# The eight experts of the first feed-forward layer as six blocks of 128 hidden rows

## The edit

The hidden rows of the eight experts, 8 x 96 = 768, are laid one after another and cut into six blocks of 128. All weights are loaded at once: gate and up weights side by side into one tile, the down weights into the free `w0`, those of an expert that crosses a block border in two pieces. Each block has its up products, SiLU and multiply. The token weights now go on the hidden rows instead of on the outputs: the selected probabilities are copied four times side by side ahead of the transposes, so that they come out four times over 128 rows; per block one product, 32 rows deep, with a 0/1 matrix gives each hidden row its group's weight for all 512 tokens. ScalarE copies that to SBUF and VectorE multiplies it in. The down products of all blocks accumulate in two PSUM banks, and VectorE adds each bank to `x` once. The `merge` load becomes four loads, and the constants grow by 248 columns.

```diff
-        "group": np.ones((P, 1)) * np.arange(G)[None, :],
+        "group": np.concatenate([(((p // 32 + 4 * k) * P + f) // I0) for k in range(2)], 1),
...
             def l0_ffn():   # SyncE
-                for k in range(NB):
-                    load(k, k)
-                with sp.Fori(0, G // NB - 1) as i:
-                    for k in range(NB):
-                        n = i * NB + k
-                        sp.wait_ge(e_down, n + 1)
-                        load(n + NB, k)
+                sp.wait_ge(out0_projected, 2)
+                for n in range(G):
+                    e = sp.value_load(dom[0:1, n:n + 1], min_val=0, max_val=E0 - 1)
+                    sp.dma_start(wfu[:, :, :, n * I0:(n + 1) * I0], a["gu0"][bass.ds(e, 1), :, :, :, :].rearrange("n p c u i -> p (n c) u i"))\
+                      .then_inc(f_loaded, 16)
+                    for b, row, first, rows in pieces(n):
+                        sp.dma_start(wfd[row:row + rows, b, :], a["dn0"][bass.ds(e, 1), first:first + rows, :].rearrange("n p f -> p (n f)"))\
+                          .then_inc(f_loaded, 16)
...
-            sp.dma_start(merge_i[:], a["merge"]).then_inc(router_loaded, 16)
+            for q in range(P // E0):
+                sp.dma_start(merge_i[q * E0:(q + 1) * E0, :], a["merge"]).then_inc(router_loaded, 16)
...
             def l0_ffn():   # TensorE
+                def up_rows(b):
+                    if b >= 3:
+                        pe.wait_ge(f_mixed, b - 2)
+                    for u in range(2):
+                        for c in range(DC):
+                            mm = pe.matmul(bank[2 * (b % 3) + u], wfu[:, c, u, b * P:(b + 1) * P], xnT[:, c, :],
+                                           start=(c == 0), stop=(c == DC - 1))
+                    mm.then_inc(e_projected, 1)
+
+                def down_rows(b):
+                    pe.wait_ge(hid_ready, b + 1)
+                    for t in range(TT):
+                        mm = pe.matmul(bank[6 + t // 2][:, (t % 2) * D:(t % 2 + 1) * D], hid0[b][:, tokens(t)], wfd[:, b, :],
+                                       start=(b == 0 and t % 2 == 0), stop=(b == NF - 1), skip_group_check=True)
+                        if t == 1:
+                            mm.then_inc(e_half_down, 1)
+                    mm.then_inc(e_down, 1)
+
+                pe.wait_ge(f_loaded, 16 * (G + sum(len(pieces(n)) for n in range(G))))
+                up_rows(0)
+                up_rows(1)
+                up_rows(2)
+                pe.wait_ge(sel_ready, 1)
+                for t in range(TT):
+                    mm = pe.transpose(bank[6][:, t * P:(t + 1) * P], pr4[:, t, :, :].rearrange("p r e -> p (r e)"), ident)
+                mm.then_inc(sel_turned, 1)
+                pe.wait_ge(selT_ready, 1)
+                for k in range(NF // 2):
+                    if k:
+                        pe.wait_ge(w_copied, 2 * k)
+                    for b in (2 * k, 2 * k + 1):
+                        own = slice(b % 4 * E0, (b % 4 + 1) * E0)
+                        mm = pe.matmul(bank[6 + b % 2], onehot[own, b // 4, :], selT[own, :], start=True, stop=True)
+                    mm.then_inc(w_summed, 1)
+                    up_rows(3 + k)
+                pe.wait_ge(w_copied, NF)
+                for b in range(NF):
+                    down_rows(b)
...
             def l0_ffn():   # VectorE
+                def mix_rows(b):
+                    v.wait_ge(silu_ready, b + 1)
+                    v.tensor_tensor(hid0[b], hid0[b], bank[2 * (b % 3) + 1], ALU.mult).then_inc(f_mixed, 1)
+
+                def weigh_rows(b):
+                    v.wait_ge(f_mixed, b + 1)
+                    v.wait_ge(w_copied, b + 1)
+                    v.tensor_tensor(hid0[b], hid0[b], w_rows[b], ALU.mult).then_inc(hid_ready, 1)
...
+                for h in range(2):
+                    own = slice(2 * h, 2 * h + 2)
+                    v.wait_ge((e_half_down, e_down)[h], NF)
+                    v.tensor_tensor(x[:, own, :], x[:, own, :], bank[6 + h].rearrange("p (t f) -> p t f", t=2), ALU.add)\
+                     .then_inc(e_added, (1, NF - 1)[h])
```

More of the change, by code:

```diff
@@ L411, in build @@
         NB = 4
-        wgu = [sb(f"wgu{k}", [P, DC, 2, P]) for k in range(NB)]
-        wdn = [sb(f"wdn{k}", [P, D]) for k in range(NB)]
+        ffn_w = sb("ffn_w", [P, NB * (2 * DC * P + D)])
+        wgu = [ffn_w[:, k * 2 * DC * P:(k + 1) * 2 * DC * P].rearrange("p (c u i) -> p c u i", c=DC, u=2) for k in range(NB)]
+        wdn = [ffn_w[:, NB * 2 * DC * P + k * D:NB * 2 * DC * P + (k + 1) * D] for k in range(NB)]
+        NF = G * I0 // P
+        wfu = ffn_w[:, 0:DC * 2 * G * I0].rearrange("p (c u i) -> p c u i", c=DC, u=2)
+        wfd = w0[:].rearrange("p w c d -> p (w c d)")[:, 0:NF * D].rearrange("p (b d) -> p b d", b=NF)
+        w_rows = [q[:].rearrange(r, p=P)[:, k * T:(k + 1) * T] for q, r in
+                  ((gate, "p t f -> p (t f)"), (scratch, "p t f -> p (t f)"), (o0T, "p c q -> p (c q)")) for k in range(2)]
+        hid0 = [kaT[:, 0, :], kaT[:, 1, :], qaT[:, 0, :], qaT[:, 1, :]] + [pa[:, k, :, :].rearrange("p t k -> p (t k)") for k in range(2)]
         hid = [kaT[:, 0, :], kaT[:, 1, :], qaT[:, 0, :], qaT[:, 1, :]]
@@ L417, in build @@
         bias1 = sb("bias1", [P, E1])
-        merge_i = sb("merge_i", [E0, 1], I32)
-        merge_f = sb("merge_f", [E0, 1])
-        onehot = sb("onehot", [E0, G])
+        merge_i = sb("merge_i", [P, 1], I32)
+        merge_f = sb("merge_f", [P, 1])
+        onehot = sb("onehot", [P, 2, P])
         dom = sb("dom", [1, G], I32)
@@ L426, in build @@
         rmax = sb("rmax", [P, TT])
-        selT = sb("selT", [E0, T])
+        pr4 = sb("pr4", [P, TT, P // E0, E0])
+        selT = sb("selT", [P, T])
         we = sb("we", [P, TT, NX])
@@ L437, in build @@
         w_summed = sem("w_summed")
+        f_loaded = sem("f_loaded")
+        w_copied = sem("w_copied")
+        f_mixed = sem("f_mixed")
         e_projected = sem("e_projected")
@@ L456, in tokens, with pieces @@
             return slice(i * P, (i + 1) * P)
-        N1 = G if 3 in stages else 0
+        N1 = NF if 3 in stages else 0
+        def pieces(e):
+            at = [e * I0, (e + 1) * I0]
+            if at[0] // P != (at[1] - 1) // P:
+                at.insert(1, at[1] // P * P)
+            return [(lo // P, lo % P, lo - e * I0, hi - lo) for lo, hi in zip(at, at[1:])]
         R1 = 1 if 3 in stages else 0
@@ L525, in l0_ffn @@
             def l0_ffn():
-                def load(n, k):
-                    e = sp.value_load(dom[0:1, bass.ds(n, 1)], min_val=0, max_val=E0 - 1)
-                    load_expert(a["gu0"], a["dn0"], I0, e, k)
-                for k in range(NB):
-                    load(k, k)
-                with sp.Fori(0, G // NB - 1) as i:
-                    for k in range(NB):
-                        n = i * NB + k
-                        sp.wait_ge(e_down, n + 1)
-                        load(n + NB, k)
+                sp.wait_ge(out0_projected, 2)
[6 more added lines that the diff above has]
+                          .then_inc(f_loaded, 16)
             def l1_xattn():
@@ L575, in l1_ffn @@
             def l1_ffn():
+                sp.wait_ge(e_down, NF)
                 for k in range(NB):
-                    if N1:
-                        sp.wait_ge(e_down, N1 - NB + k + 1)
                     load_expert(a["gu1"], a["dn1"], I1, k, k)
@@ L597, in _ @@
             if 3 in stages:
-                sp.wait_ge(router_loaded, 80)
+                sp.wait_ge(router_loaded, 128)
                 l0_ffn()
@@ L864, in l0_ffn @@
             def l0_ffn():
-                pe.wait_ge(router_loaded, 80)
+                pe.wait_ge(router_loaded, 128)
                 router(0, wr0, E0)
-                def weigh():
-                    pe.wait_ge(sel_ready, 1)
-                    for t in range(TT):
[L871 to L875, removed]
+                def up_rows(b):
[6 more added lines that the diff above has]
+                    mm.then_inc(e_projected, 1)
@@ L876, in weigh @@
                     mm.then_inc(w_summed, 1)
-                    pe.wait_ge(we_ready, 1)
-                experts(0, 0, G, I0, False, weigh)
+                    up_rows(3 + k)
+                pe.wait_ge(w_copied, NF)
+                for b in range(NF):
+                    down_rows(b)
             def l1_ffn():
-                pe.wait_ge(router_loaded, 80)
+                pe.wait_ge(router_loaded, 128)
                 router(1, wr1, E1)
-                experts(N1, N1 // NB, E1, I1, True, lambda: pe.wait_ge(we_ready, R1 + 1))
+                experts(N1, 0, E1, I1, True, lambda: pe.wait_ge(we_ready, 1))
@@ L1276, in router, with l0_ffn @@
                 act.activation(pr[:, :, 0:ne], pr[:, :, 0:ne], ACT.Exp).then_inc(r_exped, 1)
+            def l0_ffn():
+                for b in range(NF):
+                    act.wait_ge(e_projected, b + 1)
```

(39 more changed lines are left out.)

## The computation

```python
probs = softmax(x @ gate_weight.T)
top_val, top_idx = top_k(probs, 8)
top_val = top_val / sum(top_val)
w_tg = einsum('tk,tkg->tg', top_val, one_hot(merge_groups[top_idx], 8))
gu, dn = gate_up_proj[dominant_experts], down_proj[dominant_experts]
gate, up = split(einsum('th,goh->tgo', x, gu), 2)
y = einsum('tgi,ghi->tgh', silu(gate) * up, dn)
out = einsum('tg,tgh->th', w_tg, y)
```

## Baseline

| | before |
| --- | --- |
| median of 3 runs | 982.38 us (981.01 to 982.81) |
| profiled execution, its own time | 978.53 us |
| its span | 976.7 us |
| TensorE busy | 902.9 us, 92% of the span |
| share of the chain that ended last: PE / ACT / DVE / DMA | 84% / 5% / 4% / 3% |
| third sublayer, first expert product to end of last down product | 329.1 to 377.5 us |

### One profiled run, no edit

The page is one execution under the profiler, slowest core; times in us unless marked ns, Lnnn a source line. Parts: engine busy times, 40 slices in busy tenths (PEclk is TensorE's granted clock), DMA queues, the critical chain, the costliest instruction groups (busy, mean ns, idle before and its releaser), DMA issues.

```text
span 976.7 us, 27999 instructions
## 1 busy us (share of the span) xinstructions
PE 902.9 (92%) x11588; PEld 604.6 (62%) x11588; DVE 404.9 (41%) x902; ACT 442.6 (45%) x822; POOL 34.5 (4%) x56
## 2 busy tenths in 40 slices
PE   6899987999999799699999999999999996769997
PEld 4778874776677454366656666656666664555554
DVE  3676664544454544323323232323232322544444
ACT  2777771322232113366555656555565664432110
POOL 0111100000000000000000000000000000300000
PEclk9999997999999799799999999999999998798999
DMA  3222240111130041223233331323332313001321
GB/s 120 63 65 62 64 134 2 44 43 67 62 92 0 1 124 37 51 43 74 63 72 72 71 73 39 77 64 77 67 78 50 71 21 106 1 1 36 94 64 38
DMA packets 57658, 58.16 MB, mean 60 GB/s; under 512 B 13156, under 2 KB 53604, under 8 KB 56420
## 3 DMA queue, kind: packets, MB, share of 16 engines
q1 hardware_dynamic: 57572, 56.87, 22.6%
HBM read 41.81 MB, written 0.52 MB: 43 GB/s over the span
## 4 chain that ended last, share of the span: by engine, by line
PE 84%; ACT 5%; DVE 4%; DMA 3%; issue 2%; SPq 1%; DVEq 0%; POOL 0%; POOLq 0%
PE banks L959 11%; PE banks L906 9%; PE banks L827 9%; PE banks L927 8%; PE banks L974 8%; PE banks L773 6%; PE banks L834 5%; PE banks L810 3%; PE banks L791 3%; ACT wa L1322 3%; PE banks L725 2%; PE banks L669 2%; PE banks L678 2%; DMA qaT<-r_heads 2%; PE banks L803 2%
## 5 line engine op out<-in xcount | busy, mean ns | idle before, releaser
L1322 ACT ACTIVATE wa<-banks 128x1024 f32<-128x1024 f32 x192 | 186.1, 1021 | 135.6 <-PE banks L959 135.2
L959 PE MATMUL banks<-q1bd,k1n 32*128 32x256 f32 (+1 forms) x1664 | 120.6, 404 | 10.6 <-ACT wa L1322 6.0
L927 PE MATMUL banks<-w,big 128*32 128x256 f32 x1664 | 109.7, 383 | 0.0
L906 PE MATMUL banks<-big,w 128*32 128x384 f32 (+1 forms) x1024 | 103.5, 524 | 0.0
L974 PE MATMUL banks<-wa,big 128*32 128x128 f32 x3072 | 101.5, 273 | 0.0
L974 PEld LDWEIGHTS banks<-wa,big 128*32 128x32 f32 x3072 | 87.5, 110 | 15.3 <-issue 1.0
L959 PEld LDWEIGHTS banks<-q1bd,k1n 32*128 32x128 f32 (+1 forms) x1664 | 74.9, 182 | 35.2 <-ACT wa L1322 14.1
L827 PE MATMUL banks<-xnT,wgu 128*128 128x512 f32 (+1 forms) x200 | 91.9, 614 | 0.0
L927 PEld LDWEIGHTS banks<-w,big 128*32 128x32 f32 x1664 | 50.2, 110 | 59.1 <-issue 39.6
L1694 DVE COPY big<-banks 128x256 f32<-128x256 f32 x100 | 42.4, 424 | 101.8 <-PE banks L927 101.1
L827 PEld LDWEIGHTS banks<-xnT,wgu 128*128 128x128 f32 (+1 forms) x200 | 37.6, 189 | 46.1 <-issue 45.5
(11 more groups left out here) (250 smaller groups left out, 1229.4 us busy)
## 6 DMA issues: line engine op xcount, KB each, us to landing
big<-in_ctxT SPq DMA_DIRECT2D x24, 384.0 KB, 4.6
qaT<-r_heads SPq DMA_DIRECT2D x96, 96.0 KB, 3.0
wa<-in_wa SPq DMA_DIRECT2D x8, 1024.0 KB, 5.0
wgu<-in_gu SPq DMA_DIRECT2D x17, 256.0 KB, 2.7
big<-in_ctxT SPq DMA_DIRECT2D x8, 512.0 KB, 4.2
qaT<-r_heads SPq DMA_DIRECT2D x32, 128.0 KB, 3.9
ctx_k<-in_ctxT SPq DMA_DIRECT2D x27, 128.0 KB, 2.0
ctx_v<-in_ctxT SPq DMA_DIRECT2D x26, 128.0 KB, 2.0
```

The source lines that it names most:

```text
L906: mm = pe.matmul(key_bank(n, m)[own, 0:w], w1[:, 1, c, m * P + q * QR:m * P + (q + 1) * QR], ctxc[j][:, :, c, :], start=(c == 0), stop=(c ...
L927: mm = pe.matmul(value_bank(b, t)[own], ctxc[j][:, t - CHUNK[j], c, own], w1[:, 2, c, :], start=(c == 0), stop=(c == DC - 1), skip_group_c ...
L959: mm = pe.matmul(bank[4 + q][0:keys, m * 256:(m + 1) * 256], k1n[j % 2][own, m, o:o + keys], q1bd[u][own, m, :, :].rearrange("p h q -> p ( ...
L1322: act.activation(p1_half(t, m)[0:keys, :], pair[2 + m][0:keys, :], ACT.Exp, scale=HD1 ** -0.5).then_inc(p1_ready, 1)
```

## Timing with the edit

Run time went down by 1.0%.

The kernel takes 973.05 us (median of 4 runs, 971.56 to 973.58) against 982.6 us before (4 runs, 981.01 to 984.72): a ratio of 0.990, 95% interval 0.9869 to 0.9931. It is faster, by 9.6 us of the medians.

A forecast was written before the change was run, and what follows sets the result against it. TensorE was taken to bound the stretch; 10.3 - 4.1 + 1.2 + 1.0 = 8.4 us gained in the stage, less 0.5 us at the start, net about 7.9 us, gave 974.4 us, range 971.2 to 977.2.

The forecast's parts named there:

- Two blocks' worth of up and down steps go: Third sublayer's expert products on TensorE: two experts fewer save 2 x 5.16 = 10.3 us, as matmuls cost by columns.
- The six products with the 0/1 matrix: Token weights, third sublayer: 12 instructions of 512 columns, 5.2 us, replace eight small ones of 1.07 us: 4.1 us more.
- The gap ahead of the first down step goes: Third sublayer: the wait for the weights' copy and first multiply ahead of the down steps goes, saving 1.2 us.
- Of the 1.9 us that a low clock cost the first down pair, half comes back: Third sublayer's first down pair, 5.38 us at clock 0.83: about half of the 1.9 us excess stays, through the copy wait.
- VectorE's last adds hide, and the loads are there in time: End of the stage: VectorE's two late adds hide under the next sublayer's first projections; loads finish before 329 us.
- The larger constants cost 0.5 us at the start and nothing else: Kernel start: 127 KB more constants queue ahead of the load ending the first wait, 0.5 us; three further loads hide.
- The strongest way to a slower kernel: Copy wait halves TensorE's clock through 0/1-matrix products and up steps 3 to 5: 15.5 us becomes 31, 990 us; slower 0.03.

## Review

### Why the prediction was right in its total, and wrong in its terms

The forecast of 974.4 us (971.2 to 977.2, faster with a chance of 0.94) holds the measured 973.05 us. It put the gain of the changed stage, the feed-forward part of the third sublayer from its first expert product to its last down product, 2.3 us too low and took slower DMAs elsewhere at nothing. The two errors offset each other in part, so that the total came out so close is partly luck. **The main cause of the faster kernel is the packing**: 768 hidden rows in six blocks instead of eight cost TensorE a quarter less. With the token weights left out of both kernels the stage took 43.06 us in eight blocks and 32.65 in six, 10.4 us less.

- *Two blocks' worth of up and down steps go, 10.3 us, since a matmul costs by its columns.* Right: where up steps follow one another at full clock, a block of 128 took 3.43 us for them and 1.73 for its down step, just as a block of 96 did, and the saving without token weights was 10.4 us.
- *The six products with the 0/1 matrix cost 5.2 us, 4.1 more than the eight small sums.* Mis-sized: the three pairs took 1.13, 1.06 and 1.06 us, 3.3 in all, and each up step behind them 0.2 us more than 3.43, so 3.9 less the old 1.1 is 2.8 us more. Each product multiplies 32 rows of turned probabilities. The two products of a pair lie on different groups of 32 rows and run together; put on the same rows, a pair took 1.91 us, and the up step behind it 3.63 us as well. For the 0.2 us, "TensorEngine Tiling (Array Packing)" of the Trainium skill ("Key Properties") has it that a change of tiling mode drains the engine; no run here tells that apart from a weight load that could not be hidden.
- *The gap ahead of the first down step goes, 1.2 us.* Right: it was 1.3 us, and no gap stands there now.
- *Of the 1.9 us that a low clock cost the first down pair, half comes back.* Mis-sized: all of it did (granted clock 1.00 from 337 us to the end of the stage, all six down steps in 10.36 us). The prediction took it that the remaining copy wait would keep part of the loss. The kernel before with one unused product put into the 1.3 us gap, and the copy wait as it was, kept the clock at 1.00 and took 3.69 instead of 5.38 us: the copy wait alone does not drop the clock; it fell where the gap followed. The kernel with the gap filled was run once.
- The stage then sums to 10.3 - 2.8 + 1.3 + 1.9 = 10.7 us, which is what was measured; 8.4 was forecast.
- *VectorE's last adds hide, and the loads are there in time.* Right: TensorE goes from the last down product at 367.31 us straight on to the next sublayer's keys, and nothing waits for a weight.
- *The larger constants cost 0.5 us at the start and nothing else.* This is the step that failed. The wait at the start grew by 0.35 us and the first expert product came 0.5 us later, but the bytes need not be why: with 4 KB more still, that wait was 6.6 us, against 6.9 before. And elsewhere the cost was not nothing. 248 columns are 992 bytes in each partition, and every buffer behind the constants moves up by that. The DMAs' share of the window from 20 to 110 us rose from 0.21 to 0.31 at the same 61 GB/s. In the fourth sublayer VectorE's idle time for the DMAs that spread the norms rose from 47.3 to 56.1 us, and the way from the first normed keys to the fifth layer norm from 436.9 to 440.3. The same 992 bytes of zeros in the kernel before made it 0.62% slower (0.34 to 0.89%); 1024 instead of 992 bytes in the kernel after brought share, wait and way back (0.21, 46.6 us, 437.2 us). How much of it reaches the whole time is less sure. In the other two kernels with the 992 bytes, those with both products on the same rows and with no token weights, the DMAs were as slow (0.31, VectorE idle for 55.4 and 54.7 us), but the way took 438.1 and 437.6 us, against 436.7 to 437.4 without the shift. And the ratios to before, 0.990 with 992 bytes and 0.991 with 1024, do not show that the kernel after is slowed; executions at a like clock, in two different sets of runs, only hint at it (971.6 to 973.6 us with 992 bytes, 968.4 to 970.4 with 1024). "DMA: Bandwidth & Descriptors" of the Trainium skill ("How a descriptor splits into AXI transactions") says that a descriptor which does not start on a multiple of 256 bytes fetches from the boundary below, and the unused bytes cost additional bus beats; by that rule a shift of 992 bytes can make transfers dearer and one of 1024 can't, and the traces fit both (0.31 and 0.21). That this is the cause is not shown, and which boundary counts here (992 is no multiple of 64 or 128 either) wasn't tried.
- *The strongest way to a slower kernel, a clock halved through the middle of the stage, 990 us.* It did not happen: 1.00 throughout from 337 us to the end of the stage.

What stays open is the exact net gain. The medians say 9.6 us, the two profiled spans 6.0, and the interval 6.8 to 12.9 us; the scatter of the kernel before, whose median moved by 3 us between sets of runs, is as large as the terms in dispute. Nor does the stage's gain always reach the end: without token weights the stages differ by 10.4 us and the medians by 3.8 (976.86 and 973.03), as the fifth sublayer, at a low granted clock, took 6.1 us longer in the faster one.

### What to carry to other kernels

Count a matmul by its columns and its instructions: parts of 96 rows fill only three quarters of the array, and packing them across the borders of their owners pays if the per-owner factor can go on the rows. Put small products that follow one another on different groups of 32 rows, where two took 1.06 us here in place of 1.91. And when a constant or a buffer ahead of others grows, look at the DMA share of a stretch that the change does not touch; if it rose, round the growth up (here 1024 instead of 992 bytes brought it back).

### What the runs showed of the hardware that I had not expected

- 992 bytes more of constants in each partition made the same traffic cost half as much DMA time again (share 0.21 to 0.31), while a single context tile's load took 2.0 us from issue to landing in both: it shows as engine time and in the large transfers and the spreads (`big<-in_ctxT` of 512 KB 4.2 us before, 5.0 with the shift, 4.0 in the kernel after with 1024 bytes).
- TensorE at 1.95 us busy in 4 was followed by 4 us at a granted clock of 0.57; with one product more, 2.97 us busy, the clock was 1.00. More work took 1.6 us less.
- A stage made 4.9 us shorter did not make the kernel shorter: the fifth sublayer, a long chain of short work far from the change, took 50.4 us in the kernel after and 57.8 in the same kernel without token weights, with the same program for it, at granted clocks of 0.77 and 0.51 from 850 to 880 us. A whole time of a chain like this can hide a gain that the stage shows plainly.
